# Queries and keys as two 12-bit fp32r parts instead of three bf16 parts, with score and maximum matmuls on different halves of the array's rows

## The diff under test

Keys and queries are kept as two fp32r numbers (ScalarE writes the high part as fp32r, VectorE the remainder) instead of three bf16 numbers. A product has three terms of 16 rows instead of six, so a maximum matmul contracts 48 rows and a score matmul 51. The operands lie in SBUF twice: on partitions 0 to 50 for the scores, on 64 to 111 for the maxima. The 128-row diagonal mask in bf16 becomes two mask matmuls with 64 rows each, on the half that its matmul uses. The diagonal block of a row is a maximum item of its own for all four experts. The final scaling of an output row moves from VectorE to GpSimd, with two buffers for the folded sums. The one column of ones in the values is set once in the loop's own tile and no longer copied. In the projection stage ScalarE's second copy and GpSimd's subtraction disappear.

```diff
-            part = sb(st, "part", [P, 2, 3, PADDED], bf16)
-            rest = sb(st, "rest", [P, 3, BANK])
+            part = sb(st, "part", [P, 2, 2, PADDED], fp32r)
...
-        K6 = 6 * HD
-        KM = K6 + 3 * NE
+        TERMS3 = 3 * HD
+        BIAS = 2 * HD
+        KM = TERMS3 + 3
+        UP = P // 2
...
-            keys = sb(st, "keys", [P, PADDED], bf16)
-            ahead = sb(st, "ahead", [P, EARLY_KEYS], bf16)
-            query = sb(st, "query", [P, QSLOTS, NE, BANK], bf16)
-            qlast = sb(st, "qlast", [P, NE, P], bf16)
+            keys = sb(st, "keys", [P, PADDED], fp32r)
+            ahead = sb(st, "ahead", [P, EARLY_KEYS], fp32r)
+            query = sb(st, "query", [P, QSLOTS, NE, BANK], fp32r)
+            qlast = sb(st, "qlast", [P, NE, P], fp32r)
...
             def max_items(i):
-                length = (i + 1) * P
+                length = i * P
                 full, tail = length // (2 * BANK), length % (2 * BANK)
-                items = [[(e, u * 2 * BANK, 2 * BANK)] for u in range(full) for e in range(NE)]
+                items = [Item(2 * BANK, [(e, u, u * 2 * BANK, 0)]) for u in range(full) for e in range(NE)]
...
+                diagonal = [(e, diag, length, e * P) for e in range(NE)]
+                if tail == P:
+                    items += [Item(P, diagonal + [(e, full, key0, BANK + e * P) for e in range(NE)], True)]
+                else:
+                    items += [Item(P, diagonal, True)]
+                return items, diag + 1
...
+                    def scale_row(i, h):
+                        pool.wait_ge(rec_done, i + 1)
+                        nc.gpsimd.tensor_tensor(
+                            attn[:, i, bass.ds(h, 1), :].rearrange("p a (e f) -> p (a e) f", e=NE), fsum[:, i % 2, :, 0:HD],
+                            rden[:, i % 2, :].unsqueeze(2).to_broadcast([P, NE, HD]), ALU.mult).then_inc(divided, 1)
...
-                                for a, (e, key0, w) in enumerate(max_items(i)[0][j]):
-                                    for c in range(0, w, BANK):
-                                        cw = min(BANK, w - c)
-                                        diag = key0 + c + cw == (i + 1) * P
-                                        o = ps_max[n % 2][:, a * BANK + c:a * BANK + c + cw]
-                                        last = nc.tensor.matmul(o, queries_of(i)[0:K6, e], source[0:K6, key0 + c:key0 + c + cw],
-                                                                start=True, stop=not diag)
-                                        if diag:
-                                            last = nc.tensor.matmul(o[:, cw - P:cw], identb[:, :], negs[:, :], start=False, stop=True)
+                                item = max_items(i)[0][j]
+                                for a, (e, u, key0, col0) in enumerate(item.places):
+                                    on_diagonal = item.last and a < NE
+                                    for c in range(0, item.width, BANK):
+                                        cw = min(BANK, item.width - c)
+                                        last = nc.tensor.matmul(ps_max[n % 2][:, col0 + c:col0 + c + cw], queries_of(i)[UP:UP + TERMS3, e],
+                                                                source[UP:UP + TERMS3, key0 + c:key0 + c + cw],
+                                                                start=not on_diagonal or a == 0, stop=not on_diagonal)
+                                if item.last:
+                                    o = ps_max[n % 2][:, 0:BANK].rearrange("p (e s) -> p e s", e=NE)
+                                    nc.tensor.matmul(o[:, :, 64:P], mask_a[UP:P, :], mask_r[UP:P, :, :], start=False, stop=False)
+                                    last = nc.tensor.matmul(o[:, :, 0:64], mask_b[UP:P, :], mask_r[UP:P, :, :], start=False, stop=True)
...
                                 last = nc.tensor.matmul(o, keys[0:KM, j * P:(j + 1) * P], queries_of(i)[0:KM], start=True, stop=(j < i))
                                 if j == i:
-                                    last = nc.tensor.matmul(o, identb[:, :], negt[:, :, :], start=False, stop=True)
+                                    nc.tensor.matmul(o[:, :, 0:64], mask_a[0:UP, :], mask_r[0:UP, :, :], start=False, stop=False)
+                                    last = nc.tensor.matmul(o[:, :, 64:P], mask_b[0:UP, :], mask_r[0:UP, :, :], start=False, stop=True)
```

More of the change, by code:

```diff
@@ L32 @@
     ("fc2_b", P), ("fn_g", HD), ("fn_b", HD), ("fgate", 8),
-    ("ident", P), ("keep", P), ("neg_s", P), ("neg_t", P), ("inv_norm", TILES), ("phase", 3),
+    ("ident", P), ("keep", P), ("mask_a", P), ("mask_b", P), ("mask_r", 64), ("inv_norm", TILES), ("phase", 3),
 ]
@@ L42, in build @@
 def build(nc, x, txt, packed, out):
-    fp32, bf16 = mybir.dt.float32, mybir.dt.bfloat16
+    fp32, bf16, fp32r = mybir.dt.float32, mybir.dt.bfloat16, mybir.dt.float32r
     ALU, ACT, AX = mybir.AluOpType, mybir.ActivationFunctionType, mybir.AxisListType
@@ L50, in build @@
     tokens_dram = nc.dram_tensor("tokens_scratch", [BATCH, IMAGE, FEAT], fp32, kind="Internal").ap()
-    keys_dram = nc.dram_tensor("keys_scratch", [3, P + HD, PADDED], bf16, kind="Internal").ap()
-    queries_dram = nc.dram_tensor("queries_scratch", [3, P + HD, NE, PADDED], bf16, kind="Internal").ap()
+    keys_dram = nc.dram_tensor("keys_scratch", [2, P + HD, PADDED], fp32, kind="Internal").ap()
+    queries_dram = nc.dram_tensor("queries_scratch", [2, P + HD, NE, PADDED], fp32, kind="Internal").ap()
     with top:
@@ L523, in _ @@
                             n = m * NC + c
[L524 to L528, removed]
+                            if m >= 2 and c == 0:
+                                dve.wait_ge(part_out, 32 * (m - 1))
+                            dve.wait_ge(part_high, n + 1)
+                            nc.vector.scalar_tensor_tensor(part[:, m % 2, 1, c0:c0 + w], ps[4 + n % 4][:, 0:w],
+                                                           1.0 if m == 0 else float(HD) ** 0.5,
+                                                           part[:, m % 2, 0, c0:c0 + w].bitcast(fp32), ALU.mult, ALU.subtract)\
+                                .then_inc(part_low, 1)
                 @block.tensor
@@ L577, in _ @@
                             act.wait_ge(part_out, 32 * (m - 1))
[L578 to L599, removed]
                         for c, (c0, w) in enumerate(CHUNKS):
                             n = m * NC + c
-                            pool.wait_ge(part2, n + 1)
-                            nc.gpsimd.tensor_tensor(part[:, m % 2, 2, c0:c0 + w], rest[:, n % 3, 0:w], part[:, m % 2, 1, c0:c0 + w],
-                                                    ALU.subtract).then_inc(part3, 1)
+                            act.wait_ge(proj_mm, n + 1)
+                            nc.scalar.activation(part[:, m % 2, 0, c0:c0 + w], ps[4 + n % 4][:, 0:w], ACT.Copy,
+                                                 scale=1.0 if m == 0 else float(HD) ** 0.5).then_inc(part_high, 1)
                 @block.sync
@@ L649, in build @@
             identb = sb(st, "identb", [P, P], bf16)
-            negs = sb(st, "negs", [P, P], bf16)
-            negt = sb(st, "negt", [P, NE, P], bf16)
+            mask_a = sb(st, "mask_a", [P, P], bf16)
+            mask_b = sb(st, "mask_b", [P, P], bf16)
+            mask_r = sb(st, "mask_r", [P, NE, 64], bf16)
             pmax = sb(st, "pmax", [P, 2, NE, 8])
@@ L669, in build, with __init__ @@
                 "split_b", "split_c", "max_split", "bias_mm", "bias_in", "rec_done", "sum_done")]
+            class Item:
+                def __init__(self, width, places, last=False):
+                    self.width, self.places, self.last = width, places, last
+                    self.columns = width * len(places)
             def max_items(i):
-                length = (i + 1) * P
+                length = i * P
                 full, tail = length // (2 * BANK), length % (2 * BANK)
-                items = [[(e, u * 2 * BANK, 2 * BANK)] for u in range(full) for e in range(NE)]
+                items = [Item(2 * BANK, [(e, u, u * 2 * BANK, 0)]) for u in range(full) for e in range(NE)]
+                key0, diag = full * 2 * BANK, full + (tail > 0)
                 if tail > BANK:
[L677 to L680, removed]
+                    items += [Item(tail, [(e, full, key0, 0)]) for e in range(NE)]
+                elif tail > 2 * P:
+                    items += [Item(tail, [(e + a, full, key0, a * BANK) for a in range(2)]) for e in range(0, NE, 2)]
+                elif tail == 2 * P:
+                    items += [Item(tail, [(e, full, key0, e * tail) for e in range(NE)])]
+                diagonal = [(e, diag, length, e * P) for e in range(NE)]
[4 more added lines that the diff above has]
+                return items, diag + 1
             EARLY = EARLY_KEYS // P
@@ L705, in __init__ @@
                     self.order = {row: n for n, row in enumerate(rows)}
```

(69 more changed lines are left out.)

86 lines of the change are left out of this document (43 added, 43 removed).

## The program it belongs to

```python
        sx = jnp.einsum('bsh,ndh->bnsd', x, hl_w) + hl_b[None, :, None, :]
        q = jnp.einsum('bnsd,neod->bneso', sx, wq)
        k = jnp.einsum('bnsd,nod->bnso', sx, wk)
        v = jnp.einsum('bnsd,nod->bnso', sx, wv)
        causal = jnp.where(jnp.tril(jnp.ones((s, s), bool)), 0.0, -jnp.inf).astype(x.dtype)
        scores = jnp.einsum('bnesd,bntd->bnest', q, k) * d ** 0.5 + causal
        att = jax.nn.softmax(scores, axis=-1)
        qkv = jnp.einsum('bnest,bntd->bnesd', att, v)
...
```

## Baseline

| what | value |
|---|---|
| time, median of 3 | 4444.99 us (4442.61 to 4446.89) |
| span of the profiled execution | 4440.9 us |
| TensorE matmuls (PE) busy | 4001.5 us, 90% |
| TensorE weight loads (PEld) busy | 1461.0 us, 33% |
| VectorE (DVE) busy | 3315.2 us, 75% |
| ScalarE (ACT) busy | 2920.8 us, 66% |
| GpSimd (POOL) busy | 350.5 us, 8% |
| mean granted TensorE clock | 0.943 |

### One profiled run, no edit

The page is one execution under the profiler, slowest core; times in us unless marked ns, Lnnn a source line. Parts: engine busy times, 40 slices in busy tenths (PEclk is TensorE's granted clock), DMA queues, the critical chain, the costliest instruction groups (busy, mean ns, idle before and its releaser), DMA issues. The chain is left out here.

```text
span 4440.9 us, 66004 instructions
## 1 busy us (share of the span) xinstructions
PE 4001.5 (90%) x23128; PEld 1461.0 (33%) x23355; DVE 3315.2 (75%) x4096; ACT 2920.8 (66%) x5354; POOL 350.5 (8%) x1212
## 2 busy tenths in 40 slices
PE   5686999999999999999999999999999999999824
PEld 1463333333333333333333333333333333333313
DVE  7354778867886778678877787677867886778786
ACT  2414677767776777677777777677767776777621
POOL 5004000010001000000000000000010001000000
PEclk8658999999999999999999999999999999999965
DMA  1005000000000000000000000000000000000000
GB/s 57 19 1 178 21 8 5 5 22 8 8 5 22 8 8 5 19 12 5 8 11 16 8 5 8 22 8 5 5 22 8 8 5 19 12 8 5 12 0 20
DMA packets 55111, 69.56 MB, mean 16 GB/s; under 512 B 20825, under 2 KB 48601, under 8 KB 52217
## 3 DMA queue, kind: packets, MB, share of 16 engines
q1 hardware_dynamic: 54761, 65.03, 5.0%
HBM read 42.51 MB, written 22.48 MB: 15 GB/s over the span
## 5 line engine op out<-in xcount | busy, mean ns | idle before, releaser
L925 DVE TENSOR_REDUCE pmax<-ps_max 128x1 f32<-128x1024 f32 (+7 forms) x2472 | 2733.7, 1129 | 829.0 <-PE ps_max L1000 556.9
L883 ACT ACTIVATE prob<-ps_ring 128x512 f32<-128x512 f32 x4488 | 2453.8, 600 | 914.8 <-PE ps_ring L1017 808.6
L1017 PE MATMUL ps_ring<-query,keys 108*128 108x512 bf16 x4224 | 1450.5, 384 | 46.8 <-issue 35.8
L1000 PE MATMUL ps_max<-keys,query 96*128 96x512 bf16 (+3 forms) x4224 | 1217.0, 367 | 20.0 <-DVE pmax L925 9.8
L1029 PE MATMUL ps_ring<-prob,vhead 128*32 128x512 f32 x8976 | 1216.6, 605 | 4.9
L1017 PEld LDWEIGHTS ps_ring<-query,keys 108*128 108x128 bf16 x4224 | 371.0, 97 | 1277.8 <-ACT prob L883 893.2
L1000 PEld LDWEIGHTS ps_max<-keys,query 96*128 96x128 bf16 x4224 | 408.1, 98 | 382.3 <-DVE pmax L925 41.1
L855 POOL CAST mpart<-nmax 128x4 bf16<-128x4 f32 x272 | 54.5, 200 | 3438.2 <-DVE nmax L932 3415.2
L1029 PEld LDWEIGHTS ps_ring<-prob,vhead 128*32 128x32 f32 x8976 | 179.1, 108 | 410.0 <-ACT prob L883 325.1
L1003 PE MATMUL ps_max<-negs,identb 128*128 128x128 bf16 x1088 | 228.8, 221 | 0.0
L886 ACT ACTIVATE query<-ps_ring 12x512 bf16<-12x512 f32 x264 | 155.5, 589 | 98.9 <-PE ps_ring L1009 95.1
(11 more groups left out here) (175 smaller groups left out, 1837.3 us busy)
## 6 DMA issues: line engine op xcount, KB each, us to landing
query<-queries_scratch SPq DMA_DIRECT2D x402, 64.0 KB, 2.4
queries_scratch<-part SPq DMA_DIRECT2D x4, 3168.0 KB, 9.2
keys<-keys_scratch SPq DMA_DIRECT2D x18, 192.0 KB
keys_scratch<-part SPq DMA_DIRECT2D x1, 3168.0 KB, 9.2
keys<-keys_scratch SPq DMA_DIRECT2D x18, 128.0 KB
x_sb<-x_dram SPq DMA_DIRECT2D x2, 1024.0 KB, 8.4
tokens_scratch<-acc SPq DMA_DIRECT2D x8, 256.0 KB, 2.0
out_dram<-mix SPq DMA_DIRECT2D x2, 1024.0 KB
```

The lines of the kernel that those rows point to most:

```text
L883: nc.scalar.activation(prob[:, n % NP, :], ps_ring[plan.bank_of[step]][:, :], ACT.Exp).then_inc(exp_done, 1)
L925: nc.vector.tensor_reduce(dst, src, AX.X, ALU.max).then_inc(max_read, 1)
L1000: last = nc.tensor.matmul(o, queries_of(i)[0:K6, e], source[0:K6, key0 + c:key0 + c + cw], start=True, stop=not diag)
L1017: last = nc.tensor.matmul(o, keys[0:KM, j * P:(j + 1) * P], queries_of(i)[0:KM], start=True, stop=(j < i))
```

## On the chip

Slower: a run takes 3.3% more time than it did.

The changed kernel takes 4601.38 us (median of four runs, 4569.6 to 4640.31) against 4445.31 us before (4442.61 to 4446.89): a ratio of 1.0329, 95% interval 1.028 to 1.0378. It is slower, and its runs spread over 71 us where those before lie within 4 us.

What follows compares the result with a forecast made beforehand. TensorE was taken to bound the attention turns, with VectorE the bound after the change. From 4445 us, 520 us off the turns and 25 us off the projection's split gave 3900 us, range 3690 to 4300 us.

Steps and rivals of the forecast that it cites:

- 520 us off the eight turns: Attention turns: with VectorE as the new bound, busy 93%, they take 3260 us, 520 us less than 3781 us.
- loses 0.9 us: TensorE in the turns: scores and maxima on different rows run together, saving 0.9 of about 2.8 us per four blocks.
- busy 93% of the time: VectorE in the turns: it becomes the bound, floor 3030 us; estimated busy 93%, the turns take 3260 us.
- close behind: ScalarE in the turns: named with two maxima buffers and one in-order TensorE stream for the 93% VectorE estimate.
- the granted clock of 1.00: Mid-kernel window of the kernel before: TensorE busy 196.93 of 200 us at this clock.
- a shorter split: Projection stage: splitting keys and queries gets shorter, an estimated saving of some 25 us.
- Several passes over the array for each fp32r matmul: Rival, TensorE in the turns: four times 0.22 us a score, 4.6 us per four blocks, about 6000 us; no separate chance.
- No overlap: Rival, TensorE in the turns: one pass but halves not simultaneous, its sum stays, near 4420 us; no separate chance.
- ScalarE's groups: Turn length before the change: busy and idle times of ScalarE's three instruction groups, added up to 3781 us.

## Looking back

### Why the prediction was wrong

**The main cause.** The kernel became slower because of the type fp32r, not because of the halves. With everything of the change kept and only keys, queries and their copies in DRAM in bf16 instead of fp32r, the kernel took 4168.58 us: 433 us less than with fp32r (4601.38 us) and 6.2% less than the kernel before.

**The step that failed.** The prediction took 520 us off the eight turns. It reckoned that a group of four blocks, about 2.8 us of TensorE's time, loses 0.9 us when scores and maxima run side by side, because an fp32r matmul streams as fast as a bf16 one, and that VectorE then becomes the bound and is busy 93% of the time. The two kinds of matmul did run side by side, and pairs that follow one another do so after 0.23 us in fp32r and 0.22 us in bf16. But in stretches of 340 us at a granted clock of 1.00 the kernel before did 428 blocks and the changed kernel 426: 3.18 and 3.19 us for each group. The gain of 0.9 us was nothing, and VectorE was busy 79% of the time (158.40 of 200 us), as before. In its place the runs showed this:

- *Starts of the stream.* The prediction counted streaming alone and left out the weight loads, 188 ns in fp32r instead of 97 ns. With bf16 in the halves (94 ns) the kernel did 463 blocks in 340 us, 2.94 us for each group, so fp32r costs 0.25 us for a group, as much as the overlap gained. In the trace the cost stands where the stream starts anew: after a value product the second pair follows the first after 0.34 us in fp32r and 0.22 us in bf16, and after a wait for ScalarE it is 0.13 us more. There the load starts together with its matmul, and it takes 0.09 us longer than in bf16, most of the difference. That the loads are the reason is read from this; no run changed them alone. The Trainium skill, "TensorE: Matmul & The Clock Gate", section "Weight-path perf modes — Fast Weight Load (FWL) and DoubleRow", says that fast weight loads apply only to types other than FP32. It doesn't name fp32r; the 188 ns in fp32r against 94 ns with bf16 in the same place are as if fp32r counted as FP32.

- *ScalarE.* Even with bf16 in the halves a group lost 0.24 us and not 0.9 us, and the turns 245 us of the forecast 520 (3492 us instead of 3737). The prediction had ScalarE "close behind" and left 7% of the turns for it and for the buffers of maxima together; that was too little. In the traces with fp32r and with bf16 a score waits for ScalarE to free a bank before it can start (0.22 and 0.26 us in two such places), which breaks the pairs up, and the value product then blocks the stream for 1.0 us. In the changed kernel the wait is on the path: with half of the exponential left out it did 464 blocks in 340 us instead of 426, and took 4352.59 us instead of 4569.6 us; with VectorE's maxima cut in half it did 438, so VectorE isn't the bound. With bf16 in the halves neither was tried, so what holds that kernel at 2.94 us is not shown.

- *TensorE's clock.* The prediction took the granted clock of 1.00 as given. Before the change a turn ran at a mean of 0.99; the changed kernel's turns ran at 0.92 to 0.97 and took 472 us at 0.97 and 495 us at 0.92, with the same instructions. The time at the lower of the two clocks (1.2 GHz) is twice the missing share: about 28 us of the turn at 0.97, 79 us of that at 0.92, against 9 us before. 23 us more for 51 us more at the lower clock is 0.45 us each; the 19 us from 28 down to 9 would take 9 us off the 472, to 463 us, near the 464 to 468 us before. So, by this estimate, the clock accounts for the 96 us that the turns of the profiled execution lost (3833 us instead of 3737). The other runs point the same way: 4569.6 us at a mean clock of 0.911, 4581.16 at 0.905, 4621.59 at 0.895. With bf16 in the halves every turn was back at 0.99 and took 434 to 437 us.

- *The way to the first turn.* The first turn began 26 us later than before (490 instead of 464 us), where the prediction had 25 us saved on a shorter split. With two parts of four bytes instead of three of two bytes the write of one matrix to DRAM grew from 3168 to 4224 KB, and the first maxima waited 40.8 us for their queries instead of 26.1 us. With bf16 in the halves the first turn began at 439 us: the 25 us were there, with fewer bytes to write too, and the type took them and 26 us more.

**The rivals in the prediction.** Several passes over the array for each fp32r matmul (about 6000 us) did not happen: for the scores the trace has 4224 records of one kind in fp32r, as with bf16, where the fp32 value products have two for each matmul. No overlap (4420 us) did not happen either. Neither rival held the weight loads or the clock, and the prediction rested on an operation with no row in the trace before. Two of its sums are off without a bearing on the outcome: ScalarE's groups add up to 3780 us, not 3781, and the eight turns took 3737 us; and several passes, by its own 1.8 us more for each of 1122 groups, would come to some 6460 us.

**What was right.** TensorE's stream was on the path before: with half of the exponential left out, a third of ScalarE's work, the kernel before fell by only 61 us, and with the overlap in bf16 a turn went from 467 to 437 us.

**What stays open.** Why the clock falls for longer in every fp32r kernel was not found. In the changed kernel nearly all falls come around the change of turns. Ahead of one change TensorE was busy 10.54 of 11 us at a clock of 1.00, and then 11.00 of 11 us at 0.50; 28 us later it was busy only 2.62 of 10 us while the turn changed, and a little later 54.23 of 55 us, still at 0.50. It isn't the overlap, and it isn't a TensorE without work alone: with the scores over both halves in fp32r, so without overlap, a turn ran at 0.75 while TensorE was busy 99% of the time. There one fall came in the middle of a turn, after 38.60 us in which TensorE was busy throughout at 1.00, and it stayed busy, 20.00 of 20.00 us, at 0.50. The same kernel in bf16 ran at 0.97 to 0.99. Which property of the type does it (weight loads, width of the operands, the bytes that the transfers move at the change of turns) was not tried.

### What to carry to other kernels

Before a plan is built on a new operand type, time its matmul and its weight load where the stream starts anew, not only where it streams: 0.25 us for a group of four was all that the overlap had gained. When a change brings a type and a placement together, run the placement with the old type too, even if its results are coarser: here that told them apart, as the placement with two bf16 parts was 6.2% faster than before. (Its scores have some 16 bits; three bf16 parts would not fit in a half, so it doesn't replace the kernel before.) Read the granted clock of each stage of the changed kernel before its waits, since a stretch at 1.2 GHz looks like slow instructions of every kind.

### What the runs showed of the hardware that was not expected

- In fp32r a TensorE that the trace shows busy nearly without a break does not keep the full clock: 746.98 of 755 us busy at a mean of 0.75 in one turn, 600.28 of 608 us at 0.97 in another, with the same instructions and no overlap. In bf16 the same kernel had 0.99 in all turns but one (0.97).
- Adding matmuls to the changed kernel (every maximum twice) made its clock lower, 0.86 to 0.93 in the turns, where the forecast was that it would rise.
- Changing between the whole array and one half costs about 0.09 us for each pair of matmuls: 0.54 us in bf16 with such changes, 0.45 us without.
- Where the stream starts anew, fp32r costs 0.10 to 0.13 us that bf16 doesn't; pairs that follow one another on the two halves start 0.23 us apart in fp32r and 0.22 us in bf16.
